# A gated recurrence whose new state is a sum of two parts, with one recurrent product split over them

**Trace summary.** One profiled execution on the slowest core, in us unless ns is written; L12 is line 12 of the kernel. 1 busy time (PEld: TensorE's weight loads), 2 busy tenths in 40 slices (PEclk: granted clock), 3 DMA queues, 4 the chain that ended last, 5 costly groups with the idle time before them and its releaser, 6 DMA issues.

```text
span 736.4 us, 33392 instructions
## 1 busy us (share of the span) xinstructions
PE 705.5 (96%) x12892; PEld 532.1 (72%) x12892; DVE 443.7 (60%) x2715; ACT 422.3 (57%) x2689; POOL 128.4 (17%) x219
## 2 busy tenths in 40 slices
PE   8999999999999999999999999999999999999796
PEld 4677676667777777677777777777777777777685
DVE  6455555565665656666666666666666666667455
ACT  6655555556666555566666555666566656655332
POOL 2001111111110111111111111111111112222332
PEclk9999999999999999999999999999999999999999
DMA  8914000605422000063221001632210253322751
GB/s 309 349 65 177 6 6 7 234 6 182 153 90 84 14 13 14 13 218 134 92 89 57 20 14 34 244 116 77 86 54 17 89 200 99 100 96 95 285 166 51
DMA packets 45455, 76.55 MB, mean 104 GB/s; under 512 B 6284, under 2 KB 27090, under 8 KB 45170
## 3 DMA queue, kind: packets, MB, share of 16 engines
q1 hardware_dynamic: 41058, 68.40, 26.2%
q0 software_dynamic: 2368, 4.85, 2.3%
q10 hardware_dynamic: 1872, 1.18, 0.6%
HBM read 14.31 MB, written 21.04 MB: 48 GB/s over the span
## 4 chain that ended last, share of the span: by engine, by line
PE 81%; DVE 7%; ACT 4%; issue 3%; DMA 2%; SPq 0%; POOL 0%; DVEq 0%; POOLq 0%
PE nr_bank L1124 24%; PE s_bank L1124 24%; PE hid_bank_b L1124 9%; PE work L1124 7%; PE z_bank L1124 6%; PE y_bank L1124 6%; PE hid_bank_a L1124 5%; ACT r_fac L687 3%; DVE nr_bank L1017 3%; DMA xs_sb<-rows,x_index 2%; DVE s_ring L1021 1%; DVE fin_g L1101 1%; DVE hid_b L1083 1%; DVE o_sb L1105 1%; ACT h_ring L711 0%
## 5 line engine op out<-in xcount | busy, mean ns | idle before, releaser
L687 ACT ACTIVATE r_fac<-nr_bank 128x8 f32<-128x8 f32 x512 | 91.6, 179 | 248.4 <-PE nr_bank L1124 247.3
L1124 PE MATMUL s_bank<-s_ring,ws_sb 128*64 128x128 f32 x2048 | 221.2, 293 | 9.8 <-DVE s_ring L1021 2.4
L1124 PEld LDWEIGHTS nr_bank<-h_ring,w_sb 128*64 128x64 f32 x4096 | 167.4, 136 | 74.5 <-DVE h_ring L1025 71.7
L1124 PE MATMUL nr_bank<-h_ring,w_sb 128*64 128x16 f32 (+1 forms) x4096 | 213.5, 219 | 0.4 <-DVE h_ring L1025 0.2
L1017 DVE TENSOR_TENSOR_SCAN nr_bank<-r_fac,nr_bank 128x16 f32<-128x16 f32 x512 | 99.9, 195 | 157.3 <-ACT r_fac L687 152.9
L1124 PEld LDWEIGHTS s_bank<-s_ring,ws_sb 128*64 128x64 f32 x2048 | 106.9, 135 | 84.2 <-DVE s_ring L1021 53.9
L1025 DVE TENSOR_TENSOR_SCAN h_ring<-z_fac,h_ring 128x24 f32<-128x24 f32 x512 | 106.6, 208 | 97.0 <-ACT h_ring L711 96.0
L1124 PE MATMUL z_bank<-h_ring,w_sb 128*64 128x16 f32 x2048 | 142.5, 209 | 0.0
L1124 PEld LDWEIGHTS z_bank<-h_ring,w_sb 128*64 128x64 f32 x2048 | 106.2, 138 | 0.0
L711 ACT ACTIVATE h_ring<-nr_bank 128x16 f32<-128x16 f32 x512 | 95.5, 187 | 15.0 <-DVE nr_bank L1017 3.3
L709 ACT ACTIVATE z_fac<-z_bank 128x8 f32<-128x8 f32 x512 | 91.4, 179 | 1.0 <-PE z_bank L1124 0.5
(11 more groups left out here) (179 smaller groups left out, 958.2 us busy)
## 6 DMA issues: line engine op xcount, KB each, us to landing
wx<-w_all SPq DMA_DIRECT2D x66, 578.0 KB, 3.4
rows<-zeros SPq DMA_DIRECT2D x3, 4096.0 KB, 14.4
w_all<-in_w SPq DMA_DIRECT2D x2, 2048.0 KB, 15.7
xs_sb<-rows SPq DMA_DIRECT2D x54, 64.0 KB, 2.6
rows<-y_sb SPq DMA_DIRECT2D x54, 64.0 KB, 1.8
x_sb<-in_x SPq DMA_DIRECT2D x1, 1920.0 KB, 9.5
out<-o_sb SPq DMA_DIRECT2D x20, 64.0 KB
y_rows<-y_sb SPq DMA_DIRECT2D x12, 64.0 KB, 2.3
```

Of the source, the lines that this page charges most:

```text
L687: nc.scalar.activation(r_fac[:, t % 2, :, 1], r_cols(q, t), ACT.Sigmoid).then_inc(rn_ready, 1)
L1124: last = nc.tensor.matmul(out[c:c + COLS], weights[:, c:c + COLS], moving, start=start, stop=stop, skip_group_check=skip_group_check)
```

**Starting point.**

- median of 3 runs (lowest to highest): 738.36 us (738.14 to 739.0)
- profiled execution, its own time: 738.57 us
- its span in the profile: 736.4 us
- PE (matmul) busy: 705.5 us, 96%
- PEld (weight load) busy: 532.1 us, 72%
- DVE busy: 443.7 us, 60%
- ACT busy: 422.3 us, 57%
- POOL busy: 128.4 us, 17%
- DMA: 76.55 MB, mean 104 GB/s
- granted clock of TensorE, mean: 0.997

**Computes.**

```python
def step(carry, inp):
    h_ssm, h_rnn = carry
    bxt, dxt, gxt, iht = inp
    h_ssm = jax.nn.silu(h_ssm @ A.T + bxt)
    y_ssm = h_ssm @ Cw.T + Cb + dxt
    hh = h_rnn @ W_hh.T + b_hh
    i_r, i_z, i_n = jnp.split(iht, 3, axis=-1)
    h_r, h_z, h_n = jnp.split(hh, 3, axis=-1)
    r = jax.nn.sigmoid(i_r + h_r)
    z = jax.nn.sigmoid(i_z + h_z)
    n = jnp.tanh(i_n + r * h_n)
    h_rnn = (1.0 - z) * n + z * h_rnn
    y_rnn = h_rnn @ proj_w.T + proj_b
    fused = gxt[:, :1] * y_ssm + gxt[:, 1:2] * y_rnn
    return ((h_ssm, h_rnn), fused)
...
for e in range(8):
    ye = relu(x @ w1[e] + b1[e]) @ w2[e] + b2[e]
    out = out + where(expert_idx == e, ye * expert_w, 0.0)
```

**Patch.**

`h_ring` now holds twice the state, H. With v = tanh(-z/2) and n the new candidate, VectorE forms mw = (v - 1) * H(old), u = (v + 1) * n, and H = u - 0.5 * mw. The matrix of r is applied to u and to mw in two products: that of mw (`carried`) comes last in TensorE's step, that of u first in the next. The n and z products read H. The gate matrices are scaled once, at the start, on GpSimd. The r gate's 0.5 * (1 + tanh) is in the scan's data: n's column pairs hold 0.5 * h_n and i_n + 0.5 * h_n, and the n product writes both columns of a pair. ScalarE computes the s state as one Silu and writes it into `s_ring`; VectorE's multiply for it is gone. The s product has 64 weight columns, not 128, and the operands of the h products are 8 columns wide (16 for n's pairs), not 16, 32 and 16. Seeds and input terms of a tile are placed by other copies, and the layer norm, router and output pieces on VectorE stand at other steps.

```diff
-R_WIDE, N_WIDE, Z_WIDE, S_WIDE = 16, 32, 16, 128
-HW = 32
+S_WIDE = 128
...
+        h_ring = sb("h_ring", [P, 2, T, B])
+        wg = sb("wg", [P, 4 * P])
         zeros = sb("zeros", [P, BANK])
         s_ring = sb("s_ring", [P, 2, T, S_WIDE])
-        h_hist = sb("h_hist", [P, P])
         s_hist = sb("s_hist", [P, P])
 
         r_fac = sb("r_fac", [P, 2, B, 2])
-        z_fac = sb("z_fac", [P, 2, B, 3])
-        s_fac = sb("s_fac", [P, B])
+        v_fac = sb("v_fac", [P, 2, B])
+        n_fac = sb("n_fac", [P, 2, B])
+        mw = sb("mw", [P, 2, B])
+        u = sb("u", [P, 2, B])
...
+        nz_bank = [bank("nz_bank0"), bank("nz_bank1")]
+        rs_bank = [bank("rs_bank0"), bank("rs_bank1")]
...
+            for at, src, columns, by in ((WG_R, W_HH, 2 * P, 0.5), (WG_N, W_HH + 2 * P, P, 0.25), (WG_M, W_HH, P, -0.25)):
+                nc.gpsimd.tensor_scalar(wg[:, at:at + columns], w_sb[:, src:src + columns], by, None,
+                                        ALU.mult).then_inc(wg_scaled, 1)
+            nc.gpsimd.tensor_scalar(w_sb[:, W_PROJ:W_PROJ + P], w_sb[:, W_PROJ:W_PROJ + P], 0.5, None,
+                                    ALU.mult).then_inc(wg_scaled, 1)
...
-            def seed_z(q):
-                nc.scalar.copy(z_bank[:, q * P:(q + 1) * P], z_seed[:, :]).then_inc(z_seeded, 1)
-
             def seed_s(q):
-                nc.scalar.copy(s_bank[:, q * P:(q + 1) * P], s_seed[:, :]).then_inc(s_seeded, 1)
+                nc.scalar.copy(rs_bank[q][:, P:2 * P], s_seed[:, :]).then_inc(s_seeded, 1)
+
+            def seed_nh(q):
+                nc.scalar.copy(n_pairs(q, 0, P)[:, :, 0], n_seed[:, :]).then_inc(n_seeded, 1)
+
+            def copy_ni(j, q):
+                ge(eng, in_filled, j + 1)
+                nc.scalar.activation(n_pairs(q, 0, P)[:, :, 1], work[:, 0:P], ACT.Identity,
+                                     bias=n_bias[:, 0:1]).then_inc(n_seeded, 1)
+
+            def copy_z(j, q):
+                ge(eng, iz_filled, j + 1)
+                nc.scalar.activation(z_cols(q, 0, P), work[:, 0:P], ACT.Identity,
+                                     bias=gate_bias[:, 1:2]).then_inc(z_seeded, 1)
 
             def exponentials(j):
 
                 ge(eng, ld_ready, j + 1)
-                ge(eng, onehot_ready, j)
-                nc.scalar.activation(sp[:, :], ld[:, :], ACT.Sigmoid).then_inc(sp_ready, 1)
-                nc.scalar.activation(sn[:, :], ld[:, :], ACT.Sigmoid, scale=-1.0).then_inc(sp_ready, 1)
-
-            def seed_n_part(q, part):
-                half = slice(part * P, (part + 1) * P)
-                nc.scalar.copy(nr_bank[q][:, half], n_seed[:, half]).then_inc(n_seeded, 1)
+                ge(eng, prob_done, j)
+                nc.scalar.activation(sp[:, :], ld[:, :], ACT.Tanh, scale=0.5).then_inc(sp_ready, 1)
...
+                k = t % 2
                 if exists(c):
                     ge(eng, r_ready, g + 1)
-                    nc.scalar.activation(r_fac[:, t % 2, :, 1], r_cols(q, t),
-                                         ACT.Sigmoid).then_inc(rn_ready, 1)
+                    nc.scalar.activation(r_fac[:, k, :, 1], r_cols(q, t), ACT.Tanh, scale=0.5).then_inc(rn_ready, 1)
                 if 0 < g <= NT * T:
                     ge(eng, s_ready, g)
-                    if t == 5 and exists(c + 1):
-                        seed_s(1 - q)
-                    nc.scalar.activation(s_fac[0:SSM, :], s_cols(g - 1, SSM), ACT.Sigmoid).then_inc(s_fac_ready, 1)
-                late = [(kind, n) for place, (kind, n, second) in enumerate(UNITS.get(g - 1, []))
-                        if place > 0 and not second and kind in "XAC"]
-                full = exists(c) and t in (2, 5, 12)
-                for kind, n in late:
-                    if kind == "C" or not full:
-                        leave_psum(kind, n)
+                    nc.scalar.activation(s_ring[0:SSM, pq, pt, 0:B], s_cols(g - 1), ACT.Silu).then_inc(hs_ready, 1)
+                if exists(c):
+                    ge(eng, z_ready, g + 1)
+                    nc.scalar.activation(v_fac[:, k, :], z_cols(q, t), ACT.Tanh, scale=-0.5).then_inc(sig_ready, 1)
+                    ge(eng, pre_n_ready, g + 1)
+                    nc.scalar.activation(n_fac[:, k, :], n_pairs(q, t)[:, :, 1], ACT.Tanh).then_inc(tanh_ready, 1)
                 j = c - 1
                 if exists(j):
                     if t == 2:
                         ge(eng, y_filled, j + 1)
-                        nc.scalar.activation(g_sb[:, :], work[:, Y_G:Y_G + 2], ACT.Sigmoid).then_inc(gates_ready, 1)
-                    if t == 12:
-                        exponentials(j)
...
-                    nc.scalar.activation(z_fac[:, t % 2, :, 2], z_cols(g), ACT.Sigmoid).then_inc(sig_ready, 1)
-                    ge(eng, pre_n_ready, g + 1)
-                    nc.scalar.activation(scan_data(pq, pt).rearrange("p (b m) -> p b m", m=3)[:, :, 0:3:2],
-                                         n_pairs(q, t)[:, :, 1:2].to_broadcast([P, B, 2]),
-                                         ACT.Tanh).then_inc(tanh_ready, 1)
-                    if exists(c + 1):
-                        if t in (1, 2):
-                            seed_n_part(1 - q, t - 1)
-                        if t == 3:
-                            seed_r(1 - q)
-                        if t == 5:
-                            seed_z(1 - q)
-                for kind, n in late:
...
+                if exists(c + 1):
+                    if t == 1:
+                        seed_nh(1 - q)
+                    if t == 3:
+                        seed_r(1 - q)
+                    if t == 5:
+                        ge(eng, hs_ready, c * T)
+                        seed_s(1 - q)
+                    if t == 7:
+                        pre_transposed(c + 1, 1 - q)
+                    if t == 8:
+                        copy_ni(c + 1, 1 - q)
+                    if t == 13:
+                        copy_z(c + 1, 1 - q)
...
-                    pairs = nr_bank[q][:, 2 * t * B:2 * (t + 1) * B]
+                    pairs = nz_bank[q][:, 2 * t * B:2 * (t + 1) * B]
                     nc.vector.tensor_tensor_scan(pairs, r_fac[:, k, :, :].rearrange("p b k -> p (b k)"), pairs,
                                                  0.0, ALU.mult, ALU.add).then_inc(pre_n_ready, 1)
-                if 0 < g <= NT * T:
-                    ge(eng, s_fac_ready, g)
-                    nc.vector.tensor_tensor(s_ring[0:SSM, pq, pt, 0:B], s_cols(g - 1, SSM), s_fac[0:SSM, :],
-                                            ALU.mult).then_inc(hs_ready, 1)
                 if exists(c):
+                    ge(eng, sig_ready, g + 1)
+                    nc.vector.scalar_tensor_tensor(out=mw[:, k, :], in0=v_fac[:, k, :], scalar=1.0,
+                                                   in1=h_ring[:, pq, pt, :], op0=ALU.subtract,
+                                                   op1=ALU.mult).then_inc(uw_ready, 1)
                     ge(eng, tanh_ready, g + 1)
-                    nc.vector.tensor_tensor_scan(h_ring[:, q, t, 0:3 * B],
-                                                 z_fac[:, k, :, :].rearrange("p b m -> p (b m)"),
-                                                 scan_data(pq, pt), 0.0, ALU.mult, ALU.add).then_inc(h_ready, 1)
+                    nc.vector.scalar_tensor_tensor(out=u[:, k, :], in0=v_fac[:, k, :], scalar=1.0,
+                                                   in1=n_fac[:, k, :], op0=ALU.add, op1=ALU.mult).then_inc(uw_ready, 1)
+                    ge(eng, uw_ready, 2 * g + 2)
+                    nc.vector.scalar_tensor_tensor(out=h_ring[:, q, t, :], in0=mw[:, k, :], scalar=-0.5,
+                                                   in1=u[:, k, :], op0=ALU.mult, op1=ALU.add).then_inc(h_ready, 1)
...
-                for c in range(0, P, COLS):
+                for c in range(0, weights.shape[1], COLS):
...
             def state_space(g, pq, pt):
 
-                return mm(s_cols(g, width=S_WIDE), ws_sb[:, 0:P], s_ring[:, pq, pt, :],
+                return mm(s_cols(g, S_WIDE), ws_sb[:, 0:SSM], s_ring[:, pq, pt, :],
                           start=False, stop=True, skip_group_check=True)
+
+            def carried(g):
+
+                q, t = g // T % 2, g % T
+                if g == 1:
+                    eng.wait_ge(wg_scaled, WG_PARTS)
+                ge(eng, uw_ready, 2 * g - 1)
+                mm(r_cols(q, t), wg[:, WG_M:WG_M + P], mw[:, (g - 1) % 2, :], start=False, stop=True, skip_group_check=True)
 
             def count_of(kinds, u, place):
...
+                    k = (t - 1) % 2
+                    ge(eng, uw_ready, 2 * g)
+                    mm(r_cols(q, t), wg[:, WG_R:WG_R + P] if g else w_sb[:, W_HH:W_HH + P], u[:, k, :],
+                       start=False, stop=True, skip_group_check=True).then_inc(r_ready, 1)
                     ge(eng, h_ready, g)
-                    if t in (2, 3) and exists(c + 1):
-                        ge(eng, n_seeded, 2 * c + 1 + t)
```

(145 more changed lines are left out.)

137 lines of the change are left out of this document (64 added, 73 removed).

**After the run.** Run time went down by 2.9%.

The kernel takes 717.7 us (median of 4 runs, 715.6 to 717.93) against 738.25 us before (median of 4, 737.92 to 739.0). The ratio is 0.9714, 95% interval 0.9694 to 0.9734: 20.5 us less. The profiled execution took 717.93 us, its span 715.9 us.

The account below looks back on a forecast made before the run. The prediction took the recurrence's loop to set the pace, at 1.27 us per undisturbed step, falling to about 1.22 us. It took 0.04 us net a step, times 512, about 20 us off: 718 us, range 702 to 742.

Parts of the forecast that it names:

- The loop, foreseen to go from 1.27 to 1.22 us: Recurrence loop: u's 167 ns operation replaces the 208 ns scan, 0.04 us less; r's half columns may give another 0.01 us.
- The n product arrives with r's tanh: Before the scan: n's product starts 0.2 us behind r's; both legs arrive together, so n takes back no gain.
- TensorE barely has room: TensorE's work was 1.10 of 1.27 us a step; with a 0.1 us gap for H, full steps run near 1.2 us.
- Side work on VectorE delays the scan more often: VectorE gets three 167 ns operations, 0.50 us, for a 208 ns scan and short multiply; 0.04 us net gain a step.
- The way to the other side (mw and side work push u back, 748 us): On VectorE, u comes 0.09 us later in most steps: 1.31 us a step, 0.02 us more; chance of slower 0.20.

**Why the time came out as predicted, and which steps missed.**

**The main cause.** The new state is a sum, and only its last part, u, stands in the loop. An undisturbed step went from 1.265 us to 1.206 us, worth 30 us in 511 steps. About 8 us of that were given back in steps that other work disturbs. The profiled execution lost another 2.4 us at the start, most of it to the moment at which TensorE's clock rose (told at the end), and won 0.7 us behind the steps, which leaves the 20.5 us measured. The gain needed the new placement of side work too: with most of VectorE's side work back at its old steps, the kernel took 730.7 us, only some 7 us less than before the change.

**That the sum came out within 0.3 us is partly luck.** The prediction gained 0.05 us a step in the loop and gave 0.01 us back, 26 and 5 us. Measured were 30 us gained, 8 us given back in disturbed steps, and 1.7 us lost at the two ends. The misses cancel.

**The loop, foreseen to go from 1.27 to 1.22 us: right, and slightly too small.** It was priced as a scan of 208 ns that becomes an operation of 167 ns, plus 0.01 us from fewer columns in the r product. The traces have 1.206 us. From the last operation's start to r's next weight load it was 262 ns and is 219 ns: that is the shorter operation, 43 of the 60 ns. From that weight load to r's activation it was 344 ns and is 337 ns. The prediction had no term for n's tanh, which now writes 8 columns and not 16: it takes 177 ns where it took 187, and the leg from it to the last operation went from 218 to 210 ns. The causal test was to make u's operation 42 ns longer and change nothing else in the loop: the undisturbed step grew by 44 ns and the kernel took 736.3 us, nearly the whole gain gone.

The Trainium skill, page "VectorE: DVE Perf Modes", in its section on the trn2 errata, says that a VectorE operation on SBUF pays a fixed cost per instruction. It says too that an fp32 add of N columns takes (N+151)/0.96 ns, which it states as measured at 512 and 2048 columns. Carried down to 8 and 48 columns, that formula gives estimates of 166 and 207 ns. The traces agree, with 167 and 209 ns for u's operation, which is an add and a multiply in one. The 40 added columns took 42 ns, so of u's 167 ns only about 8 are its columns (an estimate from the two durations).

**The n product arrives with r's tanh: right.** H comes one operation later than u, and n's weights were loaded 0.20 us behind r's, as forecast. The scan started 0.21 us behind the start of r's tanh in an undisturbed step, the same as before the change, so it did not wait for n. With the r product made from H too, and u and mw without products of their own, an undisturbed step took 1.404 us and the kernel 804.0 us (one run). That is 65 us slower than before the change, and shows that the operation behind u costs 0.20 us when it is on the loop.

**TensorE barely has room: wrong for a step that nothing disturbs.** The prediction had full steps bound near 1.2 us by TensorE as well. Putting back 0.11 us of TensorE work in every step (the s product at 128 weight columns) cost about 2 us in all, not the 30 to 56 us that 0.06 to 0.11 us a step would make. The estimate laid the work end to end and missed that the last product of the step waits for mw: in that wait the s product's extra instructions disappeared. PEld's 91% busy is no sign of a limit, since it counts each load's 0.135 us although four of them were issued within 0.2 us.

TensorE was late on the loop in a few steps, for a reason the prediction did not name: it waits for ScalarE there. Such a step of the kernel after:

```profile
254.83 0.18 ACT L716 ACTIVATE n_fac<-nz_bank 128x8 f32<-128x8 f32 x1
254.90 0.36 ACT L700 ACTIVATE hid_a<-hid_bank_a,wx 128x128 f32<-128x128 f32 x1
...
255.04 0.17 DVE L1040 SCALAR_TENSOR_TENSOR u<-v_fac,n_fac 128x8 f32<-128x8 f32 x1
...
255.41 0.44 PE L1147 MATMUL hid_bank_a<-const_sb,xs_sb 128*64 128x128 f32 x4 [0.48 <-ACT hid_a L700]
...
255.87 0.19 PEld L1147 LDWEIGHTS rs_bank<-u,wg 128*64 128x64 f32 x3
```

and such a step of the kernel before:

```profile
262.76 0.35 ACT L680 ACTIVATE hid_a<-hid_bank_a,wx 128x128 f32<-128x128 f32 x1
...
263.07 0.17 ACT L711 ACTIVATE h_ring<-nr_bank 128x16 f32<-128x16 f32 x1
...
263.26 0.44 PE L1124 MATMUL hid_bank_a<-const_sb,xs_sb 128*64 128x128 f32 x4 [0.39 <-ACT hid_a L680]
```

A product for the experts waits until ScalarE has read (`hid_a`) the bank that it writes. The change moved that read behind n's tanh in ScalarE's order; before, it stood in front of it. The products of s, mw and u stand behind the experts' product, so that of u starts 0.83 us behind u and not 0.22. Nine steps have this wait, each at place 4, 5 or 6 of its tile. They took 1.40 or 1.60 us before and take 1.88 to 1.99 us now: together 1.8 us over the floor, and now 6.3 us. With the carried product left out (r then lacks that part of the state) r's activation was late by 0.56 us in each of them, where it was 0.67 us with it. That kernel took 715.4 us, which can hardly be told from 717.7 us.

**Side work on VectorE delays the scan more often: right in direction, with the largest term left out.** The time between r's activation and the scan, beyond its 211 ns, was 5.1 us in all before and is 10.9 us. The 8 us given back aren't VectorE's alone: 4.5 us of them fall in the nine steps in which TensorE waits for ScalarE. The prediction put a net 0.04 us on the step without pricing what the new placement of VectorE's side work does. With most of that work at its old steps and all else as changed, the kernel took 730.7 us: some 13 of the 20.5 us hang on the placement, and the scan's delay was 25.0 us in all. In one step 0 with the old placement, three long pieces stood in front of the scan, and it waited 0.61 us behind them.

**The way to the other side (mw and side work push u back, 748 us): did not happen.** mw was issued 0.13 us ahead of u and delayed nothing in an undisturbed step. Side work made some steps 0.1 to 0.25 us longer in the mean, but even in its old place that left the kernel faster than before.

**The single Silu for the smaller state** gave no time that can be told from none: with a VectorE operation of its size put back the kernel took 717.6 us. The operation fell into the gap between the scan and mw, and mw started 0.53 us behind r's activation with it and without it.

**What stays open.** How much the new placement would have given to the kernel before alone wasn't tried; its steps 0 and 5 also stood out, at 1.350 us. The 7 to 10 ns each from the narrower r product and the shorter tanh are read from the legs of a step and weren't tried by themselves. Nor was ScalarE's read of the experts' bank tried at its old place in front of n's tanh, so its 4.5 us come from the traces alone.

**What to carry to other kernels.**

In a recurrence through a linear product, ask which term of the new state comes last. Multiply that term alone as soon as it is there, and put the product of the others into an idle stretch. Here the split is worth the time of one operation, 0.20 us a step, against the same state without it, even at the price of more instructions on engines that are off the loop. Then look at what those instructions displace: with most of VectorE's long side pieces at their old steps, only a third of the gain was left. And look at what a product waits for that stands in front of the loop's own in TensorE's order.

**What the runs showed of the hardware that was not expected.**

- VectorE operations overlap: the copy of s was issued 0.09 us behind a scan of 0.18 us, and mw 0.11 us behind that. So a small operation that waits for nothing took about 0.1 us of the queue, not its 0.15 to 0.17 us.
- The start isn't the same in each execution, and most of the difference is TensorE's clock, not the change. The weight loads of the first real products show it. Before (timeline: start us, us, x instructions, [idle before]):

```profile
5.71 0.14 PEld L1124 LDWEIGHTS nr_bank<-w_sb,ct_tok 128*64 128x64 f32 x2 [0.18 <-issue]
6.04 0.14 PEld L1124 LDWEIGHTS nr_bank<-w_sb,ct_tok 128*64 128x64 f32 x2 [0.18 <-issue]
```

After:

```profile
6.33 0.24 PEld L1147 LDWEIGHTS nz_bank<-w_sb,ct_tok 128*64 128x64 f32 x2 [0.40 <-issue]
6.97 0.24 PEld L1147 LDWEIGHTS nz_bank<-w_sb,ct_tok 128*64 128x64 f32 x2 [0.40 <-issue]
```

The same pair of 384-column products took 0.33 us in one and 0.64 us in the other. The profile reads a granted clock of 1.00 over 5 to 7 us in both, but it counts a stretch without a clock record as full. The trace's first record, of the full 2.4 GHz, begins at 4.45 us before and only at 10.53 us after. In every trace here the fp32 weight loads of 64 columns in front of that record took 0.18 to 0.23 us, and those behind it, up to 20 us, 0.13 to 0.14 us. In the one stretch recorded at 1.2 GHz among the steps, 553.9 to 557.3 us of the run with the s state over VectorE, most took 0.23 us too. On the whole, the later the record, the later the first step began:

| kernel | first clock record, us | first step, us |
|---|---|---|
| s state over VectorE | 4.4 | 11.2 |
| before | 4.5 | 10.5 |
| carried product left out | 5.7 | 11.1 |
| longer u | 7.0 | 11.1 |
| s product at 128 columns | 7.3 | 11.7 |
| one r product from H | 9.3 | 12.3 |
| after | 10.5 | 12.9 |
| side work at its old steps | 10.5 | 13.1 |

With the record at 4.4 or 4.5 us, the first step began at 11.2 us with the change and at 10.5 us without it, one execution each. By these two, some 0.7 of the 2.4 us that the kernel after lost at its start would be the change's, and the rest the clock's (an estimate). TensorE's weight loads up to 3.1 us start within 0.01 us of each other in all eight, so what moves the record stays open. The Trainium skill, page "TensorE: Matmul & The Clock Gate", Part 1, says that TensorE starts at 1.2 GHz and that the moment of its rise varies from run to run. The records and the weight loads agree.
